# A graph network's gates: the relations' part from bf16 parts and bytes of counts on 96 rows, and the input weights read in a stage earlier

## The chip, the cores and the metric

The kernel runs as one launch on 1 core of one Trainium2 chip. The metric is the device time of that launch in microseconds (us): 2083.64 us before, median of 3 runs (2082.47 to 2088.14).

## What the kernel computes

The reference is a graph attention layer with a residual and a layer norm, then a gated recurrent cell over summed neighbours with a residual and a layer norm. There are 3125 nodes of 256 numbers, 50000 edges and 16 relation types. Only the second half is touched:

```
msg = h[edge_src] + relvectors[edge_rel]
red = segment_sum(msg, edge_dst)
gi = red @ w_ih.T + b_ih          # r, z, n parts of 256 columns each
gh = h @ w_hh.T + b_hh
r = sigmoid(i_r + h_r); z = sigmoid(i_z + h_z); n = tanh(i_n + r * h_n)
out = layernorm(h + (1 - z) * n + z * h)
```

The sum of relation vectors over a node's edges is the node's count of edges of each type (16 numbers) times the 16 x 256 matrix of relation vectors.

## The kernel before

Nodes are taken in 25 tiles of 128. Edges are grouped in 416 slots of 128 edges, each slot within one tile of nodes. The stages are blocks, one after the other; within a block each engine runs its own program in order, held together by semaphores, and no engine starts the next block before all have left this one.

**The gathers (stage_neighbours, L1852 and after).** GpSimd issues 416 indirect DMAs (L1882), each of which gathers 128 rows of h into one of 16 buffers. VectorE writes a one-hot matrix of the slot's destinations (L1955) and 16 columns that mark the type (L1957). TensorE multiplies them (L1919), so that columns 0 to 255 sum the neighbours and columns 256 to 271 count the types. VectorE adds the product to acc2 (L1971). In between TensorE turns h and forms gh, the hidden part of the gates (L1895 to L1906), which ScalarE copies out (L1939, L1940). SyncE reads the hidden weights at the start (L1875).

**The gates (stage_gru, L1977 and after).** SyncE reads the input weights wi (two DMAs, L2009) and the relation vectors rel (L2010) at the stage's start, and TensorE waits for all three. Then for each tile t of nodes:

- TensorE turns the 16 counts into cT (L2026, copied out by ScalarE at L2067). Into psX it turns the sum of neighbours, as a product with an identity (L2034), and adds rel times cT to it (L2036), for each half of 128 columns. ScalarE copies psX to redT (L2074). These steps run one or two tiles ahead.
- TensorE multiplies redT with wi: 512 columns for r and z (L2054, "RZ" below), then the bias (L2056) and 256 columns for n (L2058). RZ of tile t waits until VectorE has done the candidate sums (L2118) of tile t-2, whose PSUM banks it takes.
- VectorE adds gh (L2108), and ScalarE takes the sigmoid (L2088). VectorE multiplies (L2113) and adds (L2118), ScalarE takes the tanh (L2093), and VectorE mixes and takes statistics (L2123 to L2133). VectorE's order within a turn is the gate sums of tile t, the candidate sums of tile t-1 and the output of tile t-2.
- After every fifth tile ScalarE takes a root (L2096) and VectorE normalises five tiles at once (L2138, L2141), at turns 7, 12, 17 and 22 and once at the end. SyncE then stores the five tiles.

All products before are of fp32 operands, but for the bias, which is bf16.

## Time and profile before

| | |
|---|---|
| time, median of 3 runs | 2083.64 us (2082.47 to 2088.14) |
| the profiled execution's own time | 2089.05 us |
| its span, first to last instruction | 2087.3 us |
| PE busy | 1448.9 us, 69% |
| PEld (weight load) busy | 830.2 us, 40% |
| DVE busy | 1408.7 us, 67% |
| ACT busy | 640.5 us, 31% |
| POOL busy | 1072.5 us, 51% |
| mean granted TensorE clock | 0.806 |

PE is TensorE, DVE VectorE, ACT ScalarE, POOL GpSimd, SP SyncE; a q behind a name is that engine's queue, where DMAs are issued. The shares of busy time are means over stages with different limits. The two stages touched here are the last two: the gathers from 1406.6 us to 1938.2 us of the span, the gates from there to the end. In a timeline a row gives the start, how long the row's instructions took from the first start to the last end, the engine, the line, the operation with output and inputs, how many instructions were merged, and in brackets how long the engine had been idle and what ended that. The ends of matmuls are modelled, so the difference of two starts says more than a length. An fp32 matmul appears as two records. A granted clock of 1.00 is 2.4 GHz, one of 0.50 is 1.2 GHz.

### The profile page before, as it was taken

The page shows a single profiled execution, that of the slowest core. Times are in us where ns is not written, and L with a number is a line of the kernel's source. Part 1 is how long each engine was busy: PE and PEld are TensorE (multiplying, and loading weights), DVE is VectorE, ACT ScalarE, POOL GpSimd, SP SyncE. Part 2 cuts the span into 40 slices and gives each one's busy share as a digit, 9 for nine tenths or more (in the row PEclk, how much of TensorE's full clock was granted, in tenths as well). Part 3 has the DMA queues.
Part 4 walks back from the last instruction along what each step waited for, and adds up shares of the span by engine and source line. Part 5 has one row for each costly group of instructions (what it writes and reads, how often), then busy time and mean ns, then how long its engine had stood idle before and what let it go on. Part 6 is the DMA issues. An engine that isn't in the chain of part 4 may idle for free. (4 is left out here: it accounts for less than half of the span.)

```text
span 2087.3 us, 37718 instructions
## 1 busy us (share of the span) xinstructions
PE 1448.9 (69%) x6734; PEld 830.2 (40%) x6746; DVE 1408.7 (67%) x4166; ACT 640.5 (31%) x1402; POOL 1072.5 (51%) x1066
## 2 busy tenths in 40 slices
PE   1882556666666736888439888607888887888896
PEld 0331334333333425666326555403434433343453
DVE  4886545454545326999988989977556666565487
ACT  1761445444454421220126555400000000000243
POOL 3002577777777760000018888607777777777000
PEclk9995788888888875665559999957878889887898
DMA  5522788888888538999126776523333333334101
GB/s 118 143 80 67 248 313 283 300 292 297 293 292 291 219 112 299 331 313 323 47 70 209 212 221 212 165 86 114 104 105 105 104 106 104 105 105 96 24 26 37
DMA packets 248939, 363.83 MB, mean 174 GB/s; under 512 B 62423, under 2 KB 192240, under 8 KB 248804
## 3 DMA queue, kind: packets, MB, share of 16 engines
q0 software_dynamic: 53248, 156.99, 22.1%
q1 hardware_dynamic: 145330, 128.38, 20.2%
q10 hardware_dynamic: 50226, 76.90, 12.5%
q8 instruction: 55, 0.90, 0.2%
q14 instruction: 80, 0.66, 0.1%
HBM read 243.85 MB, written 124.89 MB: 177 GB/s over the span
## 5 line engine op out<-in xcount | busy, mean ns | idle before, releaser
L1190 POOL DMA_INDIRECT rows<-exchange_row,exchange_idx x416 | 426.0, 1024 | 162.9 <-issue 119.2
L1882 POOL DMA_INDIRECT neighbours_nbr<-h_rows,src_of x416 | 395.1, 950 | 179.1 <-issue 69.2
L1692 POOL TENSOR_TENSOR attend_msg<-attend_val,scores_or_h 128x512 f32<-128x512 f32 x208 | 213.6, 1060 | 348.6 <-DMA attend_val<-rows 336.8
L1919 PE MATMUL neighbours_nb_ps<-neighbours_nbr,neighbours_oh 128*128 128x272 f32 x832 | 303.5, 481 | 93.1 <-DMA neighbours_nbr<-h_rows,src_of 42.7
L1099 ACT ACTIVATE exchange_row<-exchange_psV 128x512 f32<-128x512 f32 x416 | 223.5, 604 | 304.0 <-DMA rows<-exchange_row,exchange_idx 160.4
L1175 PE MATMUL exchange_psV<-tab,exchange_hot 128*128 x1248 | 310.1, 371 | 0.0
L1971 DVE TENSOR_TENSOR acc<-acc,neighbours_nb_ps 128x272 f32 x416 | 179.1, 431 | 174.7 <-PE neighbours_nb_ps L1919 173.8
L1738 PE MATMUL attend_att_ps<-attend_msg,attend_oh 128*128 128x272 f32 x832 | 222.4, 417 | 46.9 <-DVE acc L1771 28.8
L1919 PEld LDWEIGHTS neighbours_nb_ps<-neighbours_nbr,neighbours_oh 128*128 128x128 f32 x832 | 153.8, 213 | 224.9 <-DVE neighbours_nbr L1957 172.1
L1456 PE MATMUL scores_psQ<-tab,scores_hot 128*128 x1248 | 176.8, 278 | 65.5 <-DVE scores_hot L1466 36.6
L1172 PE MATMUL exchange_psV<-parts,exchange_A6T 111*128 111x256 bf16 x416 | 128.7, 309 | 95.5 <-ACT exchange_row L1099 93.7
L1738 PEld LDWEIGHTS attend_att_ps<-attend_msg,attend_oh 128*128 128x128 f32 x832 | 142.4, 190 | 126.8 <-DVE acc L1771 86.9
L1456 PEld LDWEIGHTS scores_psQ<-tab,scores_hot 128*128 128x128 bf16 x1248 | 129.2, 107 | 109.9 <-issue 76.3
L1175 PEld LDWEIGHTS exchange_psV<-tab,exchange_hot 128*128 x1248 | 135.1, 108 | 75.6 <-issue 26.9
L1771 DVE TENSOR_TENSOR acc<-acc,attend_att_ps 128x272 f32 x416 | 161.0, 426 | 0.9 <-PE attend_att_ps L1738 0.4
L1955 DVE TENSOR_SCALAR neighbours_oh<-iota,relD 128x128 f32<-128x128 f32 x424 | 129.1, 304 | 33.3 <-PE neighbours_nb_ps L1919 19.0
L1939 ACT ACTIVATE gh<-neighbours_nb_psG 128x512 f32 x26 | 15.5, 597 | 381.8 <-PE neighbours_nb_psG L1906 381.8
L1754 DVE TENSOR_SCALAR attend_oh<-iota,by_source 128x128 f32<-128x128 f32 x212 | 97.1, 459 | 25.6 <-PE attend_att_ps L1738 25.5
L1906 PE MATMUL neighbours_nb_psG<-neighbours_wh,neighbours_hT 128*128 128x512 f32 (+1 forms) x208 | 111.7, 671 | 0.0
L1219 DVE SCALAR_TENSOR_TENSOR by_source<-scores_or_h,src_f,before 128x128 f32<-128x128 int16 x400 | 111.3, 346 | 0.4 <-DMA scores_or_h<-keyT 0.4
L1957 DVE TENSOR_SCALAR neighbours_nbr<-iota,type_of 128x16 f32<-128x16 f32 x424 | 107.6, 254 | 0.0
L1226 DVE TENSOR_TENSOR exchange_V<-scores_or_h,exchange_V 128x400 bf16<-128x400 f32 x25 | 21.3, 853 | 119.6 <-ACT exchange_V L1078 119.6
(316 smaller groups left out, 1979.2 us busy)
## 6 DMA issues: line engine op xcount, KB each, us to landing
attend_val<-rows SPq DMA_DIRECT2D x416, 128.0 KB
scores_kq<-rows ACTq DMA_DIRECT2D x208, 128.0 KB, 4.6
scores_kq<-rows SPq DMA_DIRECT2D x208, 128.0 KB, 3.6
scores_hot<-slotT SPq DMA_DIRECT2D x26, 512.0 KB
scores_or_h<-loT ACTq DMA_DIRECT2D x22, 512.0 KB
scores_or_h<-keyT ACTq DMA_DIRECT2D x22, 512.0 KB, 6.2
exchange_hot<-loD ACTq DMA_DIRECT2D x22, 512.0 KB, 5.9
exchange_rec_in<-planes SPq DMA_DIRECT2D x416, 2.0 KB
```

What stands on the lines that cost most here:

```text
L1099: act.activation(row[:, j % RING, :], psV[j % 4][:, :], ACT.Copy).then_inc(evicted, 1)
L1172: pe.matmul(ps[:, DIM:ROW], A6T[:, bass.ds(c, P)], s.parts[0:A6, 0:2 * DH], start=True, stop=False, skip_group_check=True)
L1175: last = pe.matmul(ps[:, 0:DIM + DH], chunk, s.tab[:, bass.ds(t, 1), a, 0:DIM + DH], start=False, stop=(a == 2), skip_group_check=True)
L1190: pool.indirect_dma_start(out=s.rows, out_offset=bass.IndirectOffsetOnAxis(ap=idx[:, j // G % 4, j % G:j % G + 1], axis=0), in_=row[:, j % ...
L1456: last = pe.matmul(psQ[r % BANKS][:, j % QUAD, :], hot[:, b % 3, j % SPAN * P:(j % SPAN + 1) * P], s.tab[:, bass.ds(t, 1), a, DIM + DH:], ...
L1692: pool.tensor_tensor(msg[:, half, q:q + 2, 0:DIM].rearrange("p g (h d) -> p g h d", h=H), val[:, group, q:q + 2, :].rearrange("p g (h d) - ...
L1738: pe.matmul(ps[q][:, 0:UW], oh[:, half, q, :], msg[:, half, q, :], start=True, stop=True).then_inc(summed, 1)
L1771: dve.tensor_tensor(acc[:, bass.ds(t, 1), :], acc[:, bass.ds(t, 1), :], ps[q][:, None, 0:UW], ALU.add).then_inc(added, 1)
L1882: pool.indirect_dma_start(out=nbr[j % TWO][:, 0:DIM], out_offset=None, in_=s.h_dram, in_offset=bass.IndirectOffsetOnAxis(ap=s.src_of[:, j: ...
L1919: pe.matmul(ps[q % 4][:, 0:LW], oh[:, half, q, :], nbr[half * G + q][:, :], start=True, stop=True).then_inc(summed, 1)
L1955: dve.tensor_scalar(oh[:, slot, q, :], s.iota[:, :], s.relD[:, bass.ds(n + q, 1)], None, ALU.is_equal).then_inc(oh_made, 1)
L1971: dve.tensor_tensor(s.acc2[:, bass.ds(t, 1), :], s.acc2[:, bass.ds(t, 1), :], ps[q % 4][:, None, 0:LW], ALU.add).then_inc(added, 1)
```

## The change

The relation part is rewritten so that both operands are bf16. The relation vectors are split into three bf16 parts, and each count into its low byte and its high part; 3 parts times 2 bytes times 16 types make 96 rows (R6). The second copy of each part is multiplied by 256 ahead of time.

- The 96-row matrix of parts, rel6, is made by VectorE during the gathers (relation_parts), behind the first eight one-hot pairs and ahead of VectorE's loop: 13 small instructions, most of them chained by a semaphore. It waits for six small DMAs.
- SyncE issues these six DMAs and the two of wi in the gathers' block, behind the hidden weights. It no longer issues wi and rel in the gates' block, and TensorE's wait for them there is gone.
- In the gates, ahead of VectorE's loop, the counts of tiles 0 to 4 and then 5 to 24 are cut into bytes (three instructions each). ScalarE turns them into bf16, three copies each (bytes_of, two instructions for each group of tiles). bytes_of(0) is ahead of its first copies; bytes_of(1) is between counts_copy(1) and turned_copy(0).
- For each tile TensorE turns 96 columns of counts as a bf16 product (before: 16 fp32 columns), and the product of L2036 is one of bf16 with 96 rows (before: fp32 with 16 rows).
- y, the output, now lies in the part of gh that its tile no longer needs.

```
+                for k in range(6):
+                    sp.dma_start(rel[k * NREL:(k + 1) * NREL, :], io["rel"]).then_inc(rel_in, 16)
+                for a in range(2):
+                    sp.dma_start(s.wi[:, a, :], io["wihT"][a * P:(a + 1) * P, :]).then_inc(wi_in, 16)
+                sp.wait_ge(wi_in, 32)
...
+                    link(dve.tensor_copy(twofold_i[:, :], s.pcol[0:R6, :]))
+                    link(dve.tensor_scalar(twofold_i[:, :], twofold_i[:, :], NREL, None, ALU.bitwise_and))
+                    link(dve.tensor_copy(twofold[:, :], twofold_i[:, :]))
+                    link(dve.tensor_scalar(twofold[:, :], twofold[:, :], 255.0 / NREL, 1.0, ALU.mult, ALU.add))
+                    dve.wait_ge(rel_in, 96)
+                    link(dve.tensor_scalar(rel[:, :], rel[:, :], twofold[:, :], None, ALU.mult))
+                    for k in range(3):
+                        link(dve.tensor_copy(rel_part[:, k, :], rel[:, :]))
+                        if k < 2:
+                            link(dve.tensor_tensor(rel[:, :], rel[:, :], rel_part[:, k, :], ALU.subtract))
+                    for k in range(3):
+                        rows = slice(2 * NREL * k, 2 * NREL * (k + 1))
+                        dve.tensor_copy(s.rel6[rows, :], rel_part[rows, k, :]).then_inc(rel_step, 1)
...
                 for q in range(G):
                     onehot(0, 0, q)
+                relation_parts()
...
-                for a in range(2):
-                    sp.dma_start(wi[:, a, :], io["wihT"][a * P:(a + 1) * P, :]).then_inc(loads, 16)
-                sp.dma_start(rel[:, :], io["rel"]).then_inc(loads, 16)
...
-                pe.wait_ge(loads, 16 * 3)
...
-                    pe.transpose(psC[0:NREL, 0:P], s.acc2[:, t, DIM:LW], s.ident[:, :]).then_inc(c_turned, 1)
+                    if t in (0, BATCH):
+                        pe.wait_ge(count_made, 2 if t == 0 else 4)
+                    pe.matmul(psC[0:R6, 0:P], count6[:, t, :], s.ident_b[:, :], start=True, stop=True).then_inc(c_turned, 1)
...
-                        last = pe.matmul(psX[b][:, a * P:(a + 1) * P], rel[:, a * P:(a + 1) * P], cT[:, b, :],
+                        last = pe.matmul(psX[b][:, a * P:(a + 1) * P], s.rel6[:, a * P:(a + 1) * P], cT[:, b, :],
...
+                def bytes_of(a):
+                    tiles = SOME[a]
+                    for k in range(2):
+                        act.wait_ge(cut, 3 * a + 2 + k)
+                        act.activation(count6[:, tiles, :].rearrange("p t (k c) -> p t k c", k=3)[:, :, :, k * NREL:(k + 1) * NREL],
+                                       count_i[:, 1 + k, tiles, None, :].to_broadcast([P, tiles.stop - tiles.start, 3, NREL]),
+                                       ACT.Copy).then_inc(count_made, 1)
+
+                bytes_of(0)
                 counts_copy(0)
                 counts_copy(1)
+                bytes_of(1)
                 turned_copy(0)
...
+                for a, tiles in enumerate(SOME):
+                    dve.tensor_copy(count_i[:, 0, tiles, :], s.acc2[:, tiles, DIM:LW]).then_inc(cut, 1)
+                    dve.wait_ge(cut, 3 * a + 1)
+                    dve.tensor_scalar(count_i[:, 1, tiles, :], count_i[:, 0, tiles, :], 255, None, ALU.bitwise_and).then_inc(cut, 1)
+                    dve.tensor_scalar(count_i[:, 2, tiles, :], count_i[:, 0, tiles, :], 8, None, ALU.arith_shift_right).then_inc(cut, 1)
```

## Rows read from the trace of the kernel before

**Rows 1.** Busy time of each engine, one stretch within the gates.

```profile
1980.00:2000.00 20.00, 20.00 (x77) 11.47 (x76) 17.17 (x45) 9.22 (x20) 0.00 (x0) 1.00 0.10 33
```

**Rows 2.** The gathers' line on POOL, and its waits.

```profile
L1882 POOL DMA_INDIRECT neighbours_nbr<-h_rows,src_of x416: 942/949/1022, 1407.4 to 1928.0; - x139
...
POOL neighbours_nbr L1882 <- PE neighbours_nb_ps L1919: 57.3, 188, 0.3
```

**Rows 3.** Timeline, from the end of the gathers to the first gates.

```profile
1939.05 0.80 SPq L2009 DMA_DIRECT2D gru_wi<-in_wihT  x2
...
1943.32 0.38 PE L2026 MATMUL gru_psC<-ident,acc 128*16 128x128 f32 x1 [5.73 <-DMA gru_rel<-in_rel]
...
1944.06 0.38 PE L2026 MATMUL gru_psC<-ident,acc 128*16 128x128 f32 x1 [0.36 <-ACT gru_cT L2067]
...
1944.80 0.79 PE L2036 MATMUL gru_psX<-gru_cT,gru_rel 16*128 16x128 f32 x2
...
1945.52 0.80 PE L2034 MATMUL gru_psX<-ident,acc 128*128 128x128 f32 x2
...
1949.87 3.78 PE L2054 MATMUL gru_psRZ<-gru_wi,gru_redT 128*128 128x512 f32 x4
```

**Rows 4.** Timeline, TensorE's turn in the steady gates.

```profile
1966.20 1.98 PE L2054 MATMUL gru_psRZ<-gru_wi,gru_redT 128*128 128x512 f32 x4
...
1969.72 0.48 PE L2036 MATMUL gru_psX<-gru_cT,gru_rel 16*128 16x128 f32 x2
...
1970.13 0.49 PE L2034 MATMUL gru_psX<-ident,acc 128*128 128x128 f32 x2
...
1970.96 1.98 PE L2054 MATMUL gru_psRZ<-gru_wi,gru_redT 128*128 128x512 f32 x4
```

**Rows 5.** Timeline, VectorE's turn in the steady gates.

```profile
1968.22 0.69 DVE L2108 TENSOR_TENSOR gru_pre<-gru_psRZ,gh 128x512 f32<-128x512 f32 x1 [0.82 <-PE gru_psRZ L2054]
...
1969.34 0.42 DVE L2118 TENSOR_TENSOR gru_pre_n<-gru_rn,gru_psN 128x256 f32<-128x256 f32 x1
...
1971.96 0.18 DVE L2133 BATCH_NORM_AGGREGATE gru_mv<-gru_stats 128x2 f32<-128x6 f32 x1
```

**Rows 6.** Timeline, around a batch of normalisations, and the last RZ.

```profile
2014.83 0.18 DVE L2133 BATCH_NORM_AGGREGATE gru_mv<-gru_stats 128x2 f32<-128x6 f32 x1
...
2016.74 0.69 DVE L2108 TENSOR_TENSOR gru_pre<-gru_psRZ,gh 128x512 f32<-128x512 f32 x1
...
2065.49 0.42 DVE L2118 TENSOR_TENSOR gru_pre_n<-gru_rn,gru_psN 128x256 f32<-128x256 f32 x1
...
2066.05 1.96 PE L2054 MATMUL gru_psRZ<-gru_wi,gru_redT 128*128 128x512 f32 x4 [1.44 <-DVE gru_pre_n L2118]
...
2068.55 0.69 DVE L2108 TENSOR_TENSOR gru_pre<-gru_psRZ,gh 128x512 f32<-128x512 f32 x1 [0.25 <-issue]
```

**Rows 7.** Timeline, bf16 products of 128 columns in an earlier stage.

```profile
797.44 0.39 PE L1440 MATMUL scores_psM<-ident_b,scores_mark_rows 128*128 128x128 bf16 x4
...
797.66 0.48 PE L1456 MATMUL scores_psQ<-tab,scores_hot 128*128 x4
```

**Rows 8.** Groups by line and shape: small integers on DVE, a wide copy on ACT.

```profile
L1266 DVE TENSOR_SCALAR src_of<-exchange_psX 128x8 int32<-128x8 f32 x52 | 8.1, 156 | 0.2 <-issue 0.2
...
L587 ACT ACTIVATE parts<-Wa 128x1280 bf16<-128x1280 f32 x1 | 1.3, 1269 | 3.0 <-PEq L81 3.0
```

**Rows 9.** Busy time of each engine, in stretches where the granted clock changes.

```profile
1914.00:1916.00 2.00, 0.70 (x2) 0.30 (x2) 1.56 (x7) 0.00 (x0) 1.51 (x2) 1.00 0.38 82
1916.00:1918.00 2.00, 1.22 (x2) 0.50 (x2) 1.00 (x5) 0.00 (x0) 1.39 (x3) 0.67 0.79 94
...
1954.00:1956.00 2.00, 2.00 (x10) 1.55 (x11) 0.38 (x1) 0.90 (x2) 0.00 (x0) 0.95 0.00 0
...
2073.00:2074.00 1.00, 0.00 (x0) 0.00 (x0) 0.96 (x3) 0.65 (x2) 0.00 (x0) 0.84 0.00 0
```

**Rows 10.** Timeline, VectorE early in the gathers.

```profile
1424.73 0.44 DVE L1971 TENSOR_TENSOR acc<-acc,neighbours_nb_ps 128x272 f32 x1 [1.27 <-PE neighbours_nb_ps L1919]
```

More of the change, by code:

```diff
@@ L29 @@
 NH = 2 * (J // FOUR)
+R6 = 6 * NREL
 NG = J // G
@@ L1865, in stage_neighbours @@
         hT = sb("hT", [P, 2, P], F32)
+        rel = sb("rel", [R6, DIM], F32)
+        rel_part = sb("rel_part", [R6, 3, DIM], BF16)
+        twofold_i = sb("twofold_i", [R6, 1], I32)
+        twofold = sb("twofold", [R6, 1], F32)
+        wi_in, rel_in, rel_step = sem("wi_in"), sem("rel_in"), sem("rel_step")
         gathered = [sem(f"gathered{q}") for q in range(TWO)]
@@ L1951, in _, with relation_parts, link @@
                 dve.wait_ge(zeroed, 4)
+                def relation_parts():
+                    done = [0]
+                    def link(ins):
+                        done[0] += 1
+                        ins.then_inc(rel_step, 1)
+                        dve.wait_ge(rel_step, done[0])
+                    link(dve.tensor_copy(twofold_i[:, :], s.pcol[0:R6, :]))
[11 more added lines that the diff above has]
+                        dve.tensor_copy(s.rel6[rows, :], rel_part[rows, k, :]).then_inc(rel_step, 1)
                 def onehot(n, slot, q):
@@ L1984, in stage_gru @@
         psN = [pb(f"psN{a}", [P, 512], F32) for a in range(2)]
-        wi = sb("wi", [P, 2, 3 * DIM], F32)
-        rel = sb("rel", [NREL, DIM], F32)
-        cT = sb("cT", [NREL, 2, P], F32)
+        wi = s.wi
+        cT = sb("cT", [R6, 2, P], BF16)
+        count_i = sb("count_i", [P, 3, NT, NREL], I32)
+        count6 = sb("count6", [P, NT, R6], BF16)
+        cut, count_made = sem("cut"), sem("count_made")
+        SOME = (slice(0, BATCH), slice(BATCH, NT))
         redT = sb("redT", [P, 2, 2, P], F32)
@@ L1998, in stage_gru @@
         rstd = sb("rstd", [P, NT], F32)
-        y = sb("y", [P, NT, DIM], F32)
-        loads, c_turned, cT_made, turned, T_made = sem("loads"), sem("c_turned"), sem("cT_made"), sem("turned"), sem("T_made")
+        y = s.gh[:, 0:NT, 0:DIM]
+        c_turned, cT_made, turned, T_made = sem("c_turned"), sem("cT_made"), sem("turned"), sem("T_made")
         gates, gates_n, sig, tanh_done, rooted = sem("gates"), sem("gates_n"), sem("sig"), sem("tanh_done"), sem("rooted")
@@ L2066, in counts_copy @@
                         act.wait_ge(turned, t - 1)
-                    act.activation(cT[:, t % 2, :], psC[0:NREL, 0:P], ACT.Copy).then_inc(cT_made, 1)
+                    act.activation(cT[:, t % 2, :], psC[0:R6, 0:P], ACT.Copy).then_inc(cT_made, 1)
                 def turned_copy(t):
@@ L2242, in build @@
         s.gh = sb("gh", [P, NH, 3 * DIM], F32)
+        s.wi = sb("wi", [P, 2, 3 * DIM], F32)
+        s.rel6 = sb("rel6", [R6, DIM], BF16)
         stage_neighbours(nc, s, io)
```

## The prediction

> **What bounds the kernel now.** I read the windows first, then the waits of the gathers' engine, then the timeline of both stages. In the gates TensorE is busy for all of a 20 us stretch, at a granted clock of 1.00, while VectorE has 17.2 us of work [rows 1]. So the gates are TensorE's, with VectorE close behind. The gathers are GpSimd's: 416 indirect DMAs between 1407.4 and 1928.0 us are one every 1.254 us, and the longest that one waited for TensorE is 0.3 us, which is no more than its ordinary gap (1.254 less 0.95) [rows 2]. Nothing that VectorE or TensorE does there holds it up. Between the two stages lies a hole: SyncE issues wi from 1939.05, rel behind it, and TensorE starts at 1943.32, when rel has landed, after 5.73 us of idling [rows 3]. It then works at half clock; the clock rises at about 1954.2 (a window of 0.95 from 1954 to 1956 is 0.2 us at 0.50) [rows 9].
>
> **The steady gates.** One turn of TensorE is 1970.96 less 1966.20 = 4.76 us [rows 4]. The relations' product (L2036) takes 1970.13 less 1969.72 = 0.41 us, and there are two in a turn: 0.82 us. In its place come two bf16 products of 128 columns. The trace has no such product between fp32 ones. Four of them in a row, each with its own weights, take 0.22 us at full clock, 0.055 each [rows 7]; an fp32 record of the same size takes half of 0.41, 0.205. These are the ends. I take 0.10, near the first, since the fp32 neighbours may not hide a weight load as the bf16 ones do. A turn becomes 4.76 - 0.82 + 0.20 = 4.14 us (ends 4.05 and 4.35). The turning of the counts moves 128 columns before and after, so I count no gain or loss; if it too were 0.1 us off, the turn would still lie between the ends. That its output has 96 rows and not 16 costs ScalarE nothing by the same columns.
>
> The skill has a rule on this. The Trainium skill, "TensorE: Matmul & The Clock Gate", section on back-to-back issue, gives about 81 ns for one product of 128 columns in a stream of loads and products. By it the turn would be 4.10 us. The trace has 55 ns for the bf16 stream [rows 7], so for that stream they differ and the row decides; for a mixed stream no row here decides.
>
> VectorE now becomes late. Its turn from the gate sums to the aggregate is 1971.96 less 1968.22 = 3.74 us, and with the aggregate's 0.18 at most 3.92 [rows 5], which is below 4.14. Yet every fifth turn it normalises five tiles, and then the next gate sums start 2016.74 less 2014.83 = 1.91 us after the aggregate's start [rows 6]. RZ of tile t+1 waits for the candidate sums of tile t-1. With RZ of tile t at S: the gate sums start at S + 2.02 [rows 4, 5], the candidate sums end 1.54 later [rows 5], and TensorE follows 0.14 after (2065.91 to 2066.05) [rows 6]. That is S + 3.70, so TensorE has a slack of 1.06 us now and 0.44 after the change. After a normalisation in turn t the gate sums start at S + 2.02 + 3.74 + 1.91 = S + 7.67, and RZ of tile t+2 can't start before S + 9.35. Now TensorE arrives at S + 9.52 and never notices. After the change it arrives at S + 8.28 and waits 1.07 us. This happens in turns 7, 12 and 17; the fourth, in turn 22, holds up the last RZ in the kernel before as well (1.44 us) [rows 6], and S + 9.35 stands there in both.
>
> From RZ of tile 1 to RZ of tile 22: before 21 x 4.76 = 99.96 us; after 15 x 4.14 + 3 x 9.35 = 90.15. That is **9.8 us** saved (11.2 and 6.7 at the ends), of the 13.0 us that 21 turns at 0.62 would give. From tile 22 to the end it is VectorE's chain in both: nothing. ScalarE has 9.2 us of work in 20 [rows 1] and stays free.
>
> **The start of the gates.** VectorE and ScalarE can start when SyncE does now, 1939.05. VectorE converts, masks and shifts 80 counts. An instruction of 8 columns takes 0.156 us [rows 8], one of 256 takes 0.42 [rows 5]; I take 0.2: the low bytes are there at 1939.45. For ScalarE, a copy of 128 columns takes at most 0.36 (the second turning follows the first by 0.74, of which 0.38 are the product [rows 3]), one of 1280 columns 1.27 [rows 8]. On the line between, 240 columns are 0.45, and 960 are 1.02. Two copies end at 1940.4, and TensorE starts at 1940.45 instead of 1943.32. The second turning follows at 1941.2. From there to RZ of tile 0 it is 5.81 us now (1944.06 to 1949.87), with four products of L2036 at 0.72 each (1944.80 to 1945.52) [rows 3]; at half clock I put the bf16 ones at 0.15, saving 2.3. So RZ of tile 0 starts at 1944.7, 5.1 us earlier. The cover for the large byte copies is TensorE's own preparing: ScalarE is free again at 1941.5, ends bytes_of(1) at 1943.6 and redT of tile 0 at 1944.0, 0.7 us ahead of need. Without that cover each 0.1 us of them would cost 0.1. VectorE's three instructions on 320 counts end near 1941 and lie in its idle time.
>
> When the clock rises is the open term. It rose 4.3 us after RZ of tile 0 began and 10.9 us after the first product. By the one it rises at 1949.0, by the other at 1951.3. RZ of tile 0 ends at 1948.5 and 2.43 us of full-clock work follow (now 3.05 from 1953.65 to RZ of tile 1 at 1956.7, worked back from 2066.05 by 9.35 and 99.96). So RZ of tile 1 starts at 1951.2 or 1952.3, against 1956.7: **5.0 us** saved (4.4 to 5.5; with VectorE and ScalarE dearer, 3.5).
>
> **The gathers.** Added there: 13 VectorE instructions and eight DMAs. At 0.15 to 0.45 us each the thirteen take 3 to 4 us, once, behind the first one-hots. VectorE still waits 1.27 us for TensorE at 1424.73 [rows 10], and GpSimd needs the first product back only when it reuses a buffer, 16 gathers or 20 us after its first. So it stays 1.254 us a gather. The wait for rel stands behind two weight DMAs and six small ones at 0.4 us an issue (the rate of wi, two in 0.80 [rows 3]), about 4 us from the stage's start, plus a landing like wi and rel's, 4.3 us from first issue to first use. It delays VectorE's loop and the sums behind it by a few us at worst, inside the 20. The wi and rel transfers cost nothing there for the same reason. SyncE's new wait ends long before the stage. Cost: nothing; without the buffers it would be 4 us.
>
> **The sum.** 9.8 + 5.0 = 14.8 us. Against the profiled execution (2089.05 us, 2087.3 of it span) that gives 2074.2. That execution stands 5.4 us above the median of 2083.64; taken from the median, **2068.8 us**.
>
> **The rivals.**
> - *Slower: the clock falls in the gates.* TensorE now has pauses of 1.07 us after normalisations, where it had none until the end. A turn at half clock is about 8 us (RZ alone 3.78 for 1.98 [rows 3, 4]), 3.7 more than mine. Four turns of it eat the whole gain, six make the kernel slower by over 0.3%; half the stage at half clock gives 14.8 less 40 = 25 us slower, 2109 us. For it: in the gathers the clock fell after 2 us at a busy share of 0.35 [rows 9]. Against it: the pause of 1.44 us before the last RZ did no harm (that RZ took 1.96 [rows 6]), and the clock fell only in the window from 2073, some 4 us after the last product. The Trainium skill, "TensorE: Matmul & The Clock Gate", section on a second failure mode with PSUM queues, says that short pauses between groups of matmuls are enough to make the clock swing. The pause in this trace speaks against it here. Chance 5%.
> - *VectorE holds the gates more tightly.* In the crowded turn before 2068.55 its gate sums came 4.18 us after the last ones (those lie 1.12 ahead of the candidate sums of 2065.49) [rows 5, 6], with 0.25 us of idling that no wait explains. If that is its real turn, five turns are 5 x 4.18 + 1.8 for the normalisations = 22.7 us, 4.54 each, and 21 turns save 4.6: 9.6 us in all, 2074.0. If the start also gives less (a late clock), 2076. Chance 20%.
> - *The change saves little.* The byte chain fills the hole and the bf16 products cost as much as fp32 records: 6.7 us, 2076.9. Or they hide nothing and only the start's 5.0 is left: 2078.6. Or neither comes: 2083.6. For it speaks only that the mixed stream isn't in the trace. Chance 8%.
> - *The clock is high from the start*, because TensorE's pause is 2.9 us (1940.45 less 1937.6) and not 5.73. Then preparing and RZ of tile 0 save some 4 us more: 2064 or less. Chance 7%.
>
> **How the numbers follow.** The forecast has 60%, over 2065 to 2073. The range of 2063 to 2077 takes in VectorE's rival and the ends of the product's price, and leaves out the clock's fall, the small saving and part of the fast start. The bound of 0.3% (6.3 us, what a measurement can tell from no change) is at 2077.4. Faster: 60 + 20 + 7 = 87%, less 1 for the tail: 86%. Same: 8%. Slower: the clock's 5% and one for a collision that I don't see: 6%.
>
> **What would show it.** In the profile after: TensorE's first product near 1940.5, no wait on DMA; a turn of 4.14 us in the gates with VectorE's idle time near zero; a wait of TensorE on the candidate sums of about 1 us after turns 7, 12 and 17; 416 gathers still at 1.254 us; granted clock 1.00 from tile 1 on. I am wrong if the clock shows 0.50 in the gates after tile 1, if GpSimd's gathers spread, or if the turn is above 4.4 us.

## The result: 2057.2 us, 27 us faster where 15 were forecast

| | before | after |
|---|---|---|
| time, median (lowest to highest) of 4 runs each on one chip | 2084.02 us (2082.47 to 2088.14) | 2057.22 us (2055.88 to 2065.22) |
| ratio, 95% interval | | 0.9874 (0.985 to 0.9898) |
| profiled execution's own time | 2089.05 us | 2055.88 us |
| its span | 2087.3 us | 2054.1 us |
| PE / PEld busy | 1448.9 / 830.2 us | 1419.0 / 818.7 us |
| DVE / ACT / POOL busy | 1408.7 / 640.5 / 1072.5 us | 1412.1 / 641.6 / 1068.5 us |
| mean granted clock | 0.806 | 0.811 |
| last gather's issue to end of span | 159.3 us | 136.8 us |

The direction was right, the size was not: 2068.8 was forecast, and the time lies below the range's low end of 2063. Run again beside other kernels, the changed kernel took 2062.64 us (2061.77 to 2063.83), ratio 0.9896 (0.987 to 0.9921): some 20 us faster there, and still just below the range. The two intervals overlap.

First the busy time of each engine after, in stretches of the gates (start:end, length, busy PE, PEld, DVE, ACT, POOL, granted clock, DMA share, GB/s), against [rows 1, 9].

```profile
1931.00:1932.00 1.00, 1.00 (x8) 0.94 (x7) 0.00 (x0) 1.00 (x2) 0.00 (x0) 0.50 0.00 0
1933.00:1934.00 1.00, 1.00 (x4) 0.58 (x3) 0.00 (x0) 0.80 (x2) 0.00 (x0) 0.73 0.00 0
1934.00:1935.00 1.00, 1.00 (x3) 0.19 (x1) 0.00 (x0) 0.86 (x1) 0.00 (x0) 1.00 0.00 0
...
1980.00:2000.00 20.00, 18.30 (x78) 10.28 (x76) 18.66 (x51) 9.88 (x23) 0.00 (x0) 1.00 0.10 34
...
2033.00:2034.00 1.00, 1.00 (x2) 0.33 (x1) 0.93 (x3) 0.00 (x0) 0.00 (x0) 0.50 0.34 112
```

TensorE is no longer busy all the time (18.30 of 20), and VectorE has risen from 17.17 to 18.66: the gates are now VectorE's. The clock is at full from 1933.5 until a stretch at the end.

Next the timeline after: the last sum of the gathers, the start of the gates, steady turns, a normalisation, the last RZ. It answers to [rows 3 to 6].

```profile
1926.88 0.44 DVE L2006 TENSOR_TENSOR acc<-acc,neighbours_nb_ps 128x272 f32 x1 [0.56 <-PE neighbours_nb_ps L1930]
1928.26 0.24 DVE L2190 CAST gru_count_i<-acc 128x80 int32<-128x80 f32 x1 [0.94 <-PEq L82]
...
1928.77 0.69 ACT L2115 ACTIVATE gru_count<-gru_count_i 128x240 bf16<-128x240 int32 x2 [7.31 <-DVE gru_count_i L2192]
...
1929.51 0.26 PE L2061 MATMUL gru_psC<-ident_b,gru_count 128*96 128x128 bf16 x1 [2.77 <-ACT gru_count L2115]
...
1930.68 1.88 ACT L2115 ACTIVATE gru_count<-gru_count_i 128x960 bf16<-128x960 int32 x2
...
1931.66 0.74 PE L2069 MATMUL gru_psX<-ident,acc 128*128 128x128 f32 x2
...
1932.19 0.31 PE L2071 MATMUL gru_psX<-gru_cT,rel 96*128 96x128 bf16 x1
...
1932.30 0.74 PE L2069 MATMUL gru_psX<-ident,acc 128*128 128x128 f32 x2
...
1932.94 2.24 PE L2089 MATMUL gru_psRZ<-wi,gru_redT 128*128 128x512 f32 x4
...
1944.15 0.22 PE L2071 MATMUL gru_psX<-gru_cT,rel 96*128 96x128 bf16 x1
1944.21 0.44 PE L2069 MATMUL gru_psX<-ident,acc 128*128 128x128 f32 x2
1944.48 0.22 PE L2071 MATMUL gru_psX<-gru_cT,rel 96*128 96x128 bf16 x1
1944.55 1.93 PE L2089 MATMUL gru_psRZ<-wi,gru_redT 128*128 128x512 f32 x4
...
1948.31 1.93 PE L2089 MATMUL gru_psRZ<-wi,gru_redT 128*128 128x512 f32 x4
...
1954.26 0.67 DVE L2153 TENSOR_TENSOR gru_pre<-gru_psRZ,gh 128x512 f32<-128x512 f32 x1
...
1958.08 0.67 DVE L2153 TENSOR_TENSOR gru_pre<-gru_psRZ,gh 128x512 f32<-128x512 f32 x1
...
1969.22 1.95 PE L2089 MATMUL gru_psRZ<-wi,gru_redT 128*128 128x512 f32 x4 [1.70 <-DVE gru_pre_n L2163]
...
2032.06 3.31 PE L2089 MATMUL gru_psRZ<-wi,gru_redT 128*128 128x512 f32 x4 [2.42 <-DVE gru_pre_n L2163]
```

TensorE's turn in the first tiles is 1948.31 less 1944.55 = 3.76 us (before 4.76). VectorE's turn is 1958.08 less 1954.26 = 3.82, without a pause. The bf16 product's neighbour starts 0.06 us after it (1944.15 to 1944.21, 1944.48 to 1944.55). After each normalisation TensorE waits for the candidate sums. The waits after show all four such waits (total us, times, longest):

```profile
PE gru_psRZ L2089 <- DVE gru_pre_n L2163: 7.5, 4, 2.4
```

And the gathers' line after, against [rows 2]:

```profile
L1893 POOL DMA_INDIRECT neighbours_nbr<-h_rows,src_of x416: 942/946/1025, 1397.5 to 1917.3; - x139
```

Every kernel below was laid along the same marks, from its timeline. The first three columns count from the end of the last sum of the gathers, 1926.88 + 0.44 = 1927.32 in the kernel after. RZ(1) is the start of RZ of tile 1, and an early turn is one before VectorE's turn sets the pace. "Clock up" is when the granted clock rose from 0.50 to 1.00, worked out from its mean in stretches of 1 us.

| kernel | first TensorE product | RZ of tile 0 | RZ of tile 1 | RZ(1) to RZ(22) | RZ(22) to end | early turn | clock up, after the first product |
|---|---|---|---|---|---|---|---|
| before | 5.14 | 11.69 | 18.49 | 100.03 | 30.6 | 4.76 | 10.9 |
| before, again | 5.14 | 11.70 | 18.34 | 100.03 | 30.5 | 4.76 | 10.5 |
| after | 2.19 | 5.62 | 9.69 | 85.58 | 31.5 | 3.77 | 4.0 |
| after, again | 2.19 | 5.69 | 10.63 | 85.54 | 30.6 | 3.77 | 5.8 |
| prefetch_only | 0.91 | 7.46 | 13.79 | 100.03 | 30.6 | 4.77 | 9.7 |
| late_weights | 5.79 | 9.29 | 13.34 | 85.53 | 31.5 | 3.77 | 4.0 |
| before_padded | 5.15 | 9.54 | 13.53 | 88.22 | 31.1 | 4.00 | 4.2 |
| fp32_96 | 2.19 | 6.76 | 11.37 | 87.87 | 30.0 | 4.00 | 5.8 |
| bf16_16 | 2.19 | 6.81 | 12.79 | 91.70 | 30.1 | 4.25 | 8.1 |
| before_no_rel | 5.38 | 8.22 | 12.20 | 85.47 | 31.0 | 3.68 | 3.7 |
| after_no_rel | 2.19 | 5.65 | 10.35 | 85.45 | 30.4 | 3.69 | 5.6 |
| wide_bias | 2.19 | 5.70 | 9.83 | 85.48 | 30.8 | 3.68 | 4.8 |
| pool_norm | 2.19 | 5.69 | 11.07 | 81.73 | 29.2 | 3.77 | 6.7 |
| best | 2.19 | 5.70 | 11.09 | 77.25 | 29.0 | 3.68 | 7.4 |

By these marks the two spans differ by 33.2 us: steady gates 14.5, start of the gates 8.8 (7.7 by the second execution of each kernel), gathers 1.0, the end -0.9. The other 9.9 us lie ahead of the first gather (1407.4 and 1397.5), in stages that the change does not touch.

### The profile page after: what moved, and what is told of

Its sections match the earlier page's. It is cut to its first block and busy times, and to the rows that moved or that the text cites. A ratio compares the mean times of both kernels' runs of the same rounds, so it can differ in the third digit from the quotient of the medians.

```text
span 2054.1 us, 37661 instructions
## 1 busy us (share of the span) xinstructions
PE 1419.0 (69%) x6696; PEld 818.7 (40%) x6696; DVE 1412.1 (69%) x4185; ACT 641.6 (31%) x1406; POOL 1068.5 (52%) x1066
## 5 line engine op out<-in xcount | busy, mean ns | idle before, releaser
L1930 PE MATMUL neighbours_nb_ps<-neighbours_nbr,neighbours_oh 128*128 128x272 f32 x832 | 297.9, 471 | 102.4 <-DMA neighbours_nbr<-h_rows,src_of 44.8
L1176 PE MATMUL exchange_psV<-tab,exchange_hot 128*128 x1248 | 315.4, 377 | 0.0
```

The source lines that it names most:

```text
L1176: last = pe.matmul(ps[:, 0:DIM + DH], chunk, s.tab[:, bass.ds(t, 1), a, 0:DIM + DH], start=False, stop=(a == 2), skip_group_check=True)
L1930: pe.matmul(ps[q % 4][:, 0:LW], oh[:, half, q, :], nbr[half * G + q][:, :], start=True, stop=True).then_inc(summed, 1)
```

## The experiments

In the expectations a letter names a theory, and its text says what that theory holds.

**The two kernels again**, for what two executions differ by.

> The kernel before, once more with a profile. Theory A (the 9.9 us by which the changed kernel reached its first gather earlier is mostly chance of one execution): the first gather comes anywhere between 1397 and 1408 us here, and the span lies nearer to 2082 than to 2087. Theory B (the change makes the untouched stages faster, by where its code or data lie): the first gather comes at 1407 us again, within 1.

> The changed kernel, once more. Theory A (chance in front): the first gather comes at another time than 1397.5, by several us, while the stretch from the first gather to the end stays at 657 us within 1.5. Theory B (layout): the first gather at 1397.5 again within 1. Both: the ratio to the kernel before 0.985 to 0.990.

The kernel before took 2086.7 us, beside a median of 2082.77 us over 17 runs (2079.33 to 2091.5); the kernel after 2062.64. Their first gathers came at 1404.4 and 1403.9, half a microsecond apart where the first pair had 9.9. The gates' marks repeated to 0.2 us, but for two in the kernel after, both through the clock: RZ(1), and the end (31.5 and 30.6). So theory A holds at least in part, and much of the 9.9 is chance: over 14 traces the first gather lies between 1397.3 and 1407.4, in kernels with the old gates as early as 1399.9. The groups by line show where the first pair differed, in the exchange stage, whose code is the same. Before:

```profile
L1190 POOL DMA_INDIRECT rows<-exchange_row,exchange_idx x416 | 426.0, 1024 | 162.9 <-issue 119.2 <-ACT exchange_row L1099 43.7
```

After:

```profile
L1191 POOL DMA_INDIRECT rows<-exchange_row,exchange_idx x416 | 423.1, 1017 | 160.2 <-issue 115.3 <-ACT exchange_row L1100 44.9
```

Busy and idle time together, 5.6 of the 9.9 us lie in this one line. Whether a part of the 9.9 comes from the change stays open (see the end of the section on the prediction).

**prefetch_only**: the kernel before, with wi and rel read during the gathers (and y laid into gh).

```
+                sp.dma_start(s.rel[:, :], io["rel"]).then_inc(wi_in, 16)
+                for a in range(2):
+                    sp.dma_start(s.wi[:, a, :], io["wihT"][a * P:(a + 1) * P, :]).then_inc(wi_in, 16)
...
-                pe.wait_ge(loads, 16 * 3)
```

> The kernel before, with wi and rel read during the gathers and y laid into gh, but the relations' product left in fp32 on 16 rows. My forecast gave the start of the gates 5.0 us, of which the hole is 4.3. Theory H (the hole is what pays at the start): RZ of tile 1 comes 4 to 5 us sooner after the last sum than the 18.5 us before, and the steady turn stays 4.76 us: 4 to 5 us faster in all. Theory C (the short pause also leaves the clock high or lets it rise sooner): RZ of tile 1 is 7 to 9 us sooner, as the changed kernel's was (9.7 us after the last sum): 7 to 9 us faster. Rival S (the change's gain hangs on the bf16 stream's short preparing alone): under 3 us.

Measured: 2079.87 us, ratio 0.9983 (0.9971 to 0.9995), so 3.5 us by the ratio (1.0 to 6.0). Its timeline:

```profile
1939.74 0.37 PE L2026 MATMUL gru_psC<-ident,acc 128*16 128x128 f32 x1 [1.50 <-PEq L81]
...
1941.21 0.79 PE L2036 MATMUL gru_psX<-gru_cT,rel 16*128 16x128 f32 x2
1941.93 0.80 PE L2034 MATMUL gru_psX<-ident,acc 128*128 128x128 f32 x2
...
1946.29 3.56 PE L2054 MATMUL gru_psRZ<-wi,gru_redT 128*128 128x512 f32 x4
```

TensorE starts 4.2 us sooner after the last sum, and RZ(0) and RZ(1) move by 4.2 and 4.7 us. The pause is down to 1.50 us, yet RZ(0) still takes 3.56 and the clock rises 9.7 us after the first product. A short pause does not bring a high clock here. Theory H held: RZ(1) moved by its 4 to 5 us, while the ratio's middle, 3.5, is a little below them.

**late_weights**: the kernel after, with wi read at the gates' start and TensorE waiting for it.

```
-                    sp.dma_start(s.wi[:, a, :], ...).then_inc(wi_in, 16)      # gathers
+                    sp.dma_start(wi[:, a, :], ...).then_inc(loads, 16)        # gates
+                pe.wait_ge(loads, 16 * 2)
```

> The changed kernel, but with wi read at the start of the gates' stage and TensorE waiting for it there, as before; rel6 is still made during the gathers. Steady gates as changed: VectorE's turn 3.83 us, five tiles in 20.95, so 14.5 us between RZ of tile 1 and RZ of tile 22 stay saved. Theory H: TensorE starts 3 to 4 us later than in the changed kernel, and that is all: 3 to 4 us slower than it. Theory C: the longer pause costs the high clock too and RZ of tile 1 comes 6 to 8 us later: 6 to 8 us slower than the changed kernel.

Measured: 2066.68 us, ratio 0.9917 (0.9897 to 0.9937), 4.0 us above the kernel after in the same series. TensorE's first product in its timeline:

```profile
1939.02 0.34 PE L2063 MATMUL gru_psC<-ident_b,gru_count 128*96 128x128 bf16 x1 [6.38 <-DMA wi<-in_wihT]
```

It comes 3.6 us later than in the kernel after, and RZ(1) 2.7 to 3.65 later. Both sides agree: the weights' early reading is worth 2.7 to 4.7 us. With the pause back at 6.38 us, the clock still rose 4.0 us after the first product. So the length of the pause alone does not set when the clock rises. Theory H held here too.

**fp32_96**: the kernel after, with the parts and the turned counts kept in fp32.

```
-        cT = sb("cT", [R6, 2, P], BF16)
+        cT = sb("cT", [R6, 2, P], F32)
-        s.rel6 = sb("rel6", [R6, DIM], BF16)
+        s.rel6 = sb("rel6", [R6, DIM], F32)
```

> The changed kernel with cT and rel6 kept as fp32 tiles, still 96 rows; only the type of the relations' product differs. Theory T (the type pays, and what an fp32 product costs is 0.41 us whatever its rows, with the fp32 product behind it costing 0.1 more than behind a bf16 one): TensorE's turn goes from 3.77 back to 4.7 to 4.8 us, TensorE bounds the gates again, and the kernel is 11 to 15 us slower than the changed one. Rival R (rows matter): the turn is above 5 us, since the fp32 product has six times the rows.

Measured: 2064.04 us, ratio 0.9916 (0.9895 to 0.9937), with a turn of 4.00 us. An fp32 product of 128 columns starts 0.22 us before the next one here, where the same operation on 16 rows took 0.41 [rows 4]. Theory T had given the fp32 product 0.41 whatever its rows (a turn of 4.7 to 4.8), and the rival had made it dearer with more rows (above 5). Both fell.

**before_no_rel** and **after_no_rel**: both kernels without the relations' product, the sums alone turned.

```
-                        last = pe.matmul(psX[b][:, a * P:(a + 1) * P], s.rel6[:, a * P:(a + 1) * P], cT[:, b, :],
-                                         start=False, stop=True)
```

> The kernel before with the relations' product (L2036) left out: the sums lack the relations' part. Theory T: each fp32 product costs its 0.41 us behind another fp32 one, so the turn is 4.76 - 0.82 = 3.94 us, and that is more than the 3.77 of the changed kernel, which does the relations' product as well. Rival F (an fp32 product delays its neighbours whatever they are, and the gain was 0.5 us for each one): the turn is 3.76 or less.

> The changed kernel with the relations' product left out: the sums lack the relations' part. In the changed kernel a turned half and its bf16 product take 0.335 us together, the bf16 one 0.06 of it. Theory T (the bf16 product hides the weight load of the fp32 one behind it, about 0.1 us): without it the two turned halves take 0.28 and 0.41, and TensorE's turn stays at 3.75 to 3.82 us: leaving the products out saves nothing. Rival F: each product left out saves its 0.06 us or more: 3.65 or less. The time itself moves by less than 2 us in both, since VectorE bounds the gates.

Measured, in one run each: 2063.58 and 2055.86 us. Both show 3.68 to 3.69 us in an early turn, not the 3.94 that theory T gave the first, so rival F holds for it. Its timeline:

```profile
1944.89 0.61 PE L2034 MATMUL gru_psX<-ident,acc 128*128 128x128 f32 x4
1945.33 1.88 PE L2052 MATMUL gru_psRZ<-gru_wi,gru_redT 128*128 128x512 f32 x4
...
1948.43 0.61 PE L2034 MATMUL gru_psX<-ident,acc 128*128 128x128 f32 x4
1948.96 1.96 PE L2052 MATMUL gru_psRZ<-gru_wi,gru_redT 128*128 128x512 f32 x4
```

Ahead of the first RZ here nothing waits: four records take 0.44 us (1944.89 to 1945.33). Ahead of the second it is 0.53 (1948.43 to 1948.96), so TensorE waits 0.09. Its own work is therefore 1948.43 less 1945.33, and 0.44: **3.54 us**. The two 16-row products had cost 4.76 less 3.54 = **1.22 us**, not 0.82. In after_no_rel the same count gives 3.55, so the two bf16 products of the kernel after cost 3.77 less 3.55 = 0.22 us: rival F again, at 0.11 each, of which 0.06 is the product's own start to start and 0.05 falls on its neighbours.

The turn of 3.68 is above TensorE's own 3.54. It is a floor that the prediction had put at S + 3.70: from RZ of one tile over its gate sums and the candidate sums of the tile before to the next RZ, which takes that tile's PSUM banks. The steady stretch is 85.5 us in both, the same as in the kernel after: there VectorE holds it.

**before_padded**: the kernel before, with fp32 numbers and all else as it was, but the product runs on 96 rows with zeros below the 16th.

```
-        rel = sb("rel", [NREL, DIM], F32)
-        cT = sb("cT", [NREL, 2, P], F32)
+        rel = sb("rel", [96, DIM], F32)
+        cT = sb("cT", [96, 2, P], F32)
...
+                dve.memset(rel[:, :], 0.0).then_inc(blank, 1)
+                dve.memset(cT[:, :, :], 0.0).then_inc(blank, 1)
```

> The kernel before with one thing altered: the relations' product, still fp32 and with the same numbers, takes 96 rows, of which 80 are zeros, instead of 16. wi and rel are still read at the gates' start. Theory M (a product on 16 rows runs the array in another tiling than the full one, and each step between full and small costs TensorE 0.19 us, four of them a turn): the turn goes from 4.76 to 4.0 us although the product has six times the rows; RZ of tile 1 to RZ of tile 22 takes 88 us instead of 100; the clock rises about 4 to 6 us after the first product instead of 10; 13 to 17 us faster than before. Theory K (it is the type or the counts' turning that pays): the turn stays 4.7 to 4.8 us and the time within 2 us.

Measured: 2067.31 us, ratio 0.9923 (0.9897 to 0.9949), so 16 us faster than before, with a turn of 4.00 us. Theory M held in all its numbers, and theory K fell. Its timeline, against [rows 4]:

```profile
1964.01 0.39 PE L2036 MATMUL gru_psX<-ident,acc 128*128 128x128 f32 x2
1964.23 0.39 PE L2038 MATMUL gru_psX<-gru_cT,gru_rel 96*128 96x128 f32 x2
1964.45 0.39 PE L2036 MATMUL gru_psX<-ident,acc 128*128 128x128 f32 x2
1964.67 0.39 PE L2038 MATMUL gru_psX<-gru_cT,gru_rel 96*128 96x128 f32 x2
1964.90 1.46 PE L2056 MATMUL gru_psRZ<-gru_wi,gru_redT 128*128 128x512 f32 x3
```

The starts are 0.22 apart; on 16 rows they are 0.41 apart. The columns, the types and the number of products are the same; only the rows differ (and two small memsets at the start). Four steps lead into or out of a 16-row product in a turn: 4.76 less 4.00 is 0.76, **0.19 us a step**. The Trainium skill, "TensorEngine Tiling (Array Packing)", section Key Properties, says "Changing tiling mode (not just tile) drains the TensorE", and its section Available Configurations has row tiles of 32 rows. The trace agrees with it and gives the price, 0.19 us. That the 0.19 us is such a drain is argued from the page and not shown: no row names it.

The padding changes the start too. The pause is as long as before (5.15), but the clock is up early. Its windows:

```profile
1939.00:1940.00 1.00, 1.00 (x7) 0.92 (x6) 0.00 (x0) 0.52 (x2) 0.00 (x0) 0.50 0.00 0
1940.00:1941.00 1.00, 1.00 (x8) 1.00 (x7) 0.00 (x0) 0.01 (x1) 0.00 (x0) 0.65 0.00 0
```

The 0.65 is 0.7 us at 0.50, so the clock rose at 1940.7. That is 4.2 us after the first product at 1936.55, where the three traces with 16-row fp32 products (before twice, prefetch_only) took 9.7 to 10.9.

**bf16_16**: the kernel after, with its bf16 product over the first 16 rows alone, which leaves out the other 80 rows' parts.

```
-  s.rel6[:, a * P:(a + 1) * P], cT[:, b, :],
+  s.rel6[0:NREL, a * P:(a + 1) * P], cT[0:NREL, b, :],
```

> The changed kernel, but the relations' product reads only the first 16 of the 96 rows (bf16 still), so five of its six parts are left out of the sums. Theory M: a small product between full ones costs its two steps whatever its type: TensorE's turn goes from 3.77 to 4.4 to 4.6 us, with a sixth of the rows. Theory K (bf16 is what pays): 3.77 or less.

Measured: 2069.74 us (one run), with a turn of 4.25 us. Its timeline:

```profile
1945.08 0.44 PE L2069 MATMUL gru_psX<-ident,acc 128*128 128x128 f32 x2
1945.45 0.23 PE L2071 MATMUL gru_psX<-gru_cT,rel 16*128 16x128 bf16 x1
1945.60 0.49 PE L2069 MATMUL gru_psX<-ident,acc 128*128 128x128 f32 x2
1946.03 0.22 PE L2071 MATMUL gru_psX<-gru_cT,rel 16*128 16x128 bf16 x1
1946.18 1.98 PE L2089 MATMUL gru_psRZ<-wi,gru_redT 128*128 128x512 f32 x4
```

From the first start to RZ it is 1.10 us, in the kernel after 0.68 (1943.87 to 1944.55). The turn is 0.48 longer, 0.12 a step. That is longer, as theory M said and theory K did not, but less than M's 4.4 to 4.6: with a bf16 product a step is cheaper. The kernel was 9 us slower than wide_bias, below, in the same series. Rows and type are two effects, and each shows alone.

**wide_bias**: the kernel after, with the bias products (6 rows) of both stages on 128 rows; the parts below the sixth row are zero. The cut is from the gates.

```
-  pe.matmul(out, s.ones_b[0:6, :], s.parts[0:6, ...
+  pe.matmul(out, s.ones_b[:, :], s.parts[:, ...
```

> The changed kernel with the bias products of both stages (6 rows) on all 128 rows, the others zeros, so that no product of the steady gates leaves the full tiling. Theory M: from RZ to RZ TensorE needs 3.4 to 3.6 us in the first tiles instead of 3.77, by two steps fewer. VectorE's 3.83 us and its normalisations bound the gates as they did, so RZ of tile 1 to RZ of tile 22 stays 85.5 us within 0.5, and the time moves by under 2 us. Theory K: 3.77 in the first tiles too.

Measured: 2060.8 us (2057.83 to 2066.88), ratio 0.9898 (0.9867 to 0.9929). TensorE's own work falls from 3.77 to 3.47 us, inside the expected 3.4 to 3.6: 0.30 for two steps, 0.15 each. Part of it is in RZ and the bias (1.88 us together instead of 2.07), part in the n products behind (0.86 instead of 0.97). Early turns stand on the floor of 3.68. RZ(1) to RZ(22) is 85.48 us, the same as before this edit, since VectorE sets it: a real saving on an engine that is no longer the bound.

**pool_norm**: the kernel after, with the normalisation of the first 20 tiles on GpSimd, which is idle in the gates.

```
+            @block.gpsimd
+            def _(pool):
+                for k in range(NT // BATCH - 1):
+                    pool.wait_ge(inverted, k + 1)
+                    for t in range(k * BATCH, (k + 1) * BATCH):
+                        pool.tensor_scalar(y[:, t, :], y[:, t, :], mv[:, t, 0:1], rstd[:, t:t + 1],
+                                           ALU.subtract, ALU.mult).then_inc(normed, 1)
```

> The changed kernel with the normalisation of the first 20 tiles on GpSimd, which has nothing to do in the gates; VectorE keeps the last five and the reciprocals. Theory V (VectorE bounds the gates, and TensorE's waits of 1.70, 1.70, 1.70 and 2.42 us are its normalisations): the waits go or fall under 0.3 us, five tiles take 19.1 to 19.4 us instead of 20.95, and the kernel is 6 to 8 us faster than the changed one. Rival P (GpSimd and VectorE slow each other on SBUF): VectorE's instructions of 256 columns take longer than 0.42 us while GpSimd works, and the gain is under 3 us.

Measured: 2058.51 us (2053.69 to 2061.97), ratio 0.988 (0.986 to 0.9899), 4 us below the changed kernel's 2062.64, where 6 to 8 were expected. RZ(1) to RZ(22) fell by 3.8 us, and the waits of 1.70 and 2.42 are down to 0.17 and 0.67. The two ratios' intervals overlap, so the stretch in the trace is the firmer evidence of a gain. Two of its groups by line:

```profile
L2178 DVE TENSOR_TENSOR gh<-gru_rz,gru_w 128x256 f32<-128x256 f32 x25 | 11.7, 469 | 0.9
...
L2059 POOL TENSOR_SCALAR gh<-gh,gru_mv,gru_rstd 128x256 f32<-128x256 f32 x20 | 27.0, 1360 | 87.9 <-DVE gru_rstd L2191 87.9
```

VectorE's turn of 3.82 remains while GpSimd is idle. While it normalises, VectorE's turn is 4.0 us (gate sums at 1970.23 and 1974.23). The operation of L2178 takes 0.58 us instead of 0.42 in those turns (a mean of 469 ns over all 25 against 425 in the kernel after), and that of L2166 up to 0.56 instead of 0.41. So rival P's mechanism is there as well, and five tiles take 19.65 us, not 19.1 to 19.4; but it costs less than the normalisations did, and theory V's gain is the larger part.

**best**: wide_bias and pool_norm together, and the last addition of tiles 0 to 22 on GpSimd. To make room for it, VectorE's statistics and ScalarE's root come a turn later as well, so this run does not tell the parts of its gain apart.

```
+                for t in range(NT - 2):
+                    pool.wait_ge(blended, t + 1)
+                    pool.tensor_tensor(y[:, t, :], w1[:, t % 2, :], s.h[:, t, :], ALU.add).then_inc(y_made, 1)
```

> wide_bias, and in the gates GpSimd takes over the last addition of each tile but two (y = w1 + h) and the normalisation of the first 20 tiles. If VectorE is what bounds the changed kernel's gates, its turn falls from 3.83 to about 3.4 us and its stalls go: RZ of tile 1 to RZ of tile 22 takes 72 to 77 us instead of 85.5, and the kernel is 8 to 12 us faster than the changed one, 28 to 34 us faster than before. Rival P (GpSimd slows VectorE on shared memory, as its multiply of pool_norm went from 427 to 469 ns): 80 us or more, 5 us faster than the changed one at best.

Measured: 2053.19 us (2049.93 to 2054.5), ratio 0.9854 (0.9829 to 0.9879): 31 us below the kernel before and 7.6 below wide_bias in the same series. Its windows and two groups by line:

```profile
1980.00:2000.00 20.00, 19.90 (x89) 12.16 (x88) 17.65 (x45) 10.31 (x24) 11.28 (x12) 1.00 0.10 34
```

```profile
L2062 POOL TENSOR_SCALAR gh<-gh,gru_mv,gru_rstd 128x256 f32<-128x256 f32 x20 | 25.2, 1262 | 0.0
L2067 POOL TENSOR_TENSOR gh<-gru_w,scores_or_h 128x256 f32<-128x256 f32 x23 | 16.7, 725 | 77.6 <-DVE gru_w L2194 77.6
```

VectorE is down to 17.65 of 20, and 21 turns take 77.25 us, 3.68 each, just outside the 72 to 77 expected. VectorE now waits for RZ in each turn:

```profile
1958.68 0.69 DVE L2175 TENSOR_TENSOR gru_pre<-gru_psRZ,gh 128x512 f32<-128x512 f32 x1 [0.21 <-PE gru_psRZ L2111]
```

TensorE's own work is 3.47 us as in wide_bias, so it waits some 0.2 us as well. No engine holds the gates now; the loop between TensorE and VectorE over the PSUM banks does, the floor of 3.68.

## Why the prediction fell short

**The turn of TensorE: the step that failed.** I took 4.76 - 0.82 + 0.20 = 4.14 us; it was 3.77. The term for the new products was right: 0.20 for two, measured 0.22. The term for the old ones was the mistake: taking out two 16-row products saves 1.22 us (before_no_rel), not 0.82. I had priced them by their own starts and left every neighbour as it was. These are the turn's parts from start to start, in us, of an early turn, with waits left out. Half 1 and half 2 are the turned halves (L2034 in the kernel before) and product is the relations' product (L2036); of the four records of before_no_rel each half is given two.

| kernel | RZ | bias | n | counts | half 1 | product | half 2 | product | turn |
|---|---|---|---|---|---|---|---|---|---|
| before (fp32, 16 rows) | 1.92 | 0.21 | 0.96 | 0.11 | 0.32 | 0.41 | 0.42 | 0.41 | 4.76 |
| before_padded (fp32, 96 rows) | 1.82 | 0.20 | 0.97 | 0.11 | 0.22 | 0.23 | 0.22 | 0.22 | 3.99 |
| before_no_rel | 1.82 | 0.21 | 0.97 | 0.10 | 0.22 | | 0.22 | | 3.54 |
| after (bf16, 96 rows) | 1.86 | 0.21 | 0.97 | 0.05 | 0.28 | 0.06 | 0.27 | 0.07 | 3.77 |
| bf16_16 (bf16, 16 rows) | 1.92 | 0.20 | 0.97 | 0.06 | 0.37 | 0.15 | 0.43 | 0.15 | 4.25 |
| wide_bias (after, bias on 128 rows) | 1.77 | 0.11 | 0.86 | 0.06 | 0.27 | 0.06 | 0.28 | 0.06 | 3.47 |

The missing 0.40 us lay in what stands beside the 16-row products: RZ behind one started 0.10 us dearer, and the two turned halves 0.10 and 0.20. The rows of before showed it, beside those in [rows 4]:

```profile
1969.29 0.27 PE L2026 MATMUL gru_psC<-ident,acc 128*16 128x128 f32 x1
1969.40 0.39 PE L2034 MATMUL gru_psX<-ident,acc 128*128 128x128 f32 x2
...
1970.55 0.48 PE L2036 MATMUL gru_psX<-gru_cT,gru_rel 16*128 16x128 f32 x2
```

The same turned half, 128 columns in fp32, takes 0.32 us in front of one 16-row product (1969.40 to 1969.72) and 0.42 between two (1970.13 to 1970.55), while RZ's columns cost 0.24 for as many (four records of 512 in 1.92). Nothing in the working explained that. My ends of 4.05 and 4.35 came only from the bf16 product's price and so missed it. Undoing one thing at a time splits the turn: row padding 0.76, bf16 type 0.23.

**VectorE: right mechanism, short stalls.** The forecast had TensorE the bound outside the normalisations, and stalls of 1.07 us after three of them. With TensorE's own work at 3.77, VectorE's 3.82 holds every turn, so that TensorE waits 1.70 us each time (9.48 us for the two turns around it, 9.35 forecast; S + 3.70 and the loop were right). RZ(1) to RZ(22) took 85.58 us, not 90.15: 14.5 us saved, not 9.8. Of these, the padding alone gives 11.8 (before_padded) and bf16 the last 2.6 (to 85.6, where VectorE stops it). The rival in which VectorE's real turn is 4.18 did not come; that VectorE holds the gates did, at 3.82.

**The start: the second step that failed.** I forecast 5.0 us; it was 8.8, and 7.7 by the second pair.
- TensorE's first product at 2.27 after the last sum: measured 2.19. The bytes took a little less than forecast: 0.69 us for two copies of 240 columns where I had 0.9, with VectorE's 0.24 and 0.20 where I had 0.2 each. The large copies took 1.88, not two of 1.02, and held nobody up.
- From there to RZ(0) I had 4.25 us; it was 3.43. The steps between sizes were gone here as well. At half clock a turned half beside 16-row products takes 0.73 (1941.93 to 1942.66 in prefetch_only); here it takes 0.53 (1931.66 to 1932.19), four times, and a bf16 product 0.11 where I had put 0.15.
- From RZ(0) to RZ(1) I had 6.5 to 7.6, with the clock up 4.3 us after RZ(0)'s start. It was up 0.6 us after it, and the stretch took 4.07 (4.94 the second time). Both anchors that I had for the clock came from a preparing with 16-row products. In the kernels without them it rose 3.7 to 7.4 us after the first product, and in bf16_16, whose 16-row products are bf16, 8.1. The same kernel differs by 1.8 us from one execution to the next (4.0 and 5.8). What within the preparing decides it stays open; the runs show the order, not the rule.

**The early reading of wi and rel** is right in kind, and both sides measure it: 3.5 us by prefetch_only's ratio, 4.0 by late_weights.

**The gathers** cost nothing, as said: 416 gathers in 519.8 us, 1.2525 each, against 1.254 [rows 2]. VectorE's 13 added instructions took 3.9 us (1406.83 to 1410.68), where I had 3 to 4.

**The clock in the gates.** The slower rival did not come: pauses of 1.70 us left the clock at 1.00 three times. Yet something like its mechanism showed at the end. Ahead of the last RZ the pause grew from 1.44 us [rows 6] to 2.42, the clock went to 0.50 about 0.5 us after that RZ began (at 2032.5, by a mean of 0.76 from 2032 to 2033; the stretch at 2033 is above), and it took 3.31 us instead of 1.96. Eight of the traces have a last pause of 2.2 to 2.7 us. In six of them the clock fell during the last RZ (after twice, late_weights, before_padded, before_no_rel, wide_bias), and in two it stayed at 1.00 until TensorE was done: fp32_96 after 2.22 us, and after_no_rel after the same 2.42:

```profile
2033.21 1.96 PE L2087 MATMUL gru_psRZ<-wi,gru_redT 128*128 128x512 f32 x4 [2.42 <-DVE gru_pre_n L2161]
```

The price follows the moment of the fall. From RZ(22) to the end it is 31.5 us where the clock fell 0.5 us into the last RZ, 31.0 to 31.1 at 0.7 to 0.9, 30.8 at 1.2, 30.6 at 1.4, and 30.4 in after_no_rel, where it did not fall. So the clock cost the kernel after up to 1.1 us. The prediction took the end as the same in both kernels. It had left out that a TensorE that is done earlier waits longer for the same candidate sums.

The rival of a high clock from the start had the right sum (2064 or less) by luck: prefetch_only had the short pause and no early clock.

**What stays open** is the last few us. The stage marks give some 22 to 23 us for the change (14.5 + 7.7 to 8.8 + 1.0 in the gathers, less 0.9 at the end), and the two measured ratios lie on both sides of it, at 26 and 22. The first gather lies between 1397.3 and 1407.4 in the 14 traces, at a mean of 1404.3 in the five with the old gates and 1400.1 in the nine with the changed ones. That would be 4 us more for the change, in stages whose code it does not touch; with a scatter of 2 to 3 us within each group it may also be chance.

## What to carry to other kernels

A product over few rows costs more than its own time when its neighbours use the full array: look at the time of the neighbours, and if zeros can fill the unused rows, that one edit may be the cheapest there is (16 us here). When an operation's duration is out of line with its columns, find out why before pricing its removal, for the removal may change the rest as well: leave it out in one run, and the turn's difference is its price. And once an engine falls below the next one, look for the turn of the second: here VectorE stopped the gain at 3.82, and then a loop over the PSUM banks at 3.68.

## What the runs showed of the hardware

- A step between a 16-row product and a 96- or 128-row one cost 0.19 us with fp32 products and 0.12 with bf16 ones, a mean over steps in both directions (four a turn: 0.76 and 0.48). Two steps to and from a 6-row bf16 product cost 0.30 together. Where between 16 and 96 rows this sets in was not tried.
- An fp32 product of 128 columns (two records) starts 0.22 us before its successor in a stream of fp32 products on 96 or 128 rows. One in bf16 among fp32 neighbours starts 0.06 before, and the fp32 product behind it takes 0.27 to 0.28, so that it costs the turn 0.11.
- With 16-row fp32 products in the preparing the granted clock rose 9.7 to 10.9 us after the first product (3 traces), in the others 3.7 to 8.1 (11 traces). The length of the pause did not order them: 4.0 us with that product 2.2 us after the last sum, 4.0 with it 5.8 us after.
- Pauses of TensorE of up to 1.99 us in the gates left the clock at 1.00. After pauses of 2.2 to 2.7 us it fell to 0.50 within 1.4 us in six traces and stayed at 1.00 in two.
- GpSimd normalised 128x256 fp32 in 1.26 to 1.36 us and added it in 0.73, where VectorE takes 0.41 and 0.42. Moved to an idle GpSimd, the slower operations made the kernel faster, at a price in two of VectorE's operations: 0.58 and up to 0.56 us instead of 0.42 and 0.41 while GpSimd normalised.
